# First attention units of a four-layer kernel on eight cores: first maxima together, first head pair by halves, fillers left out

**Trace summary.** The page is one execution under the profiler, slowest core; times in us unless marked ns, Lnnn a source line. Parts: engine busy times, 40 slices in busy tenths (PEclk is TensorE's granted clock), DMA queues, the critical chain, the costliest instruction groups (busy, mean ns, idle before and its releaser), DMA issues.

```text
span 270.7 us, 6082 instructions; the slowest of 8 cores (267.4 to 270.7 us)
## 1 busy us (share of the span) xinstructions
PE 248.2 (92%) x2111; PEld 194.9 (72%) x2111; DVE 199.4 (74%) x492; ACT 177.8 (66%) x507; POOL 107.1 (40%) x184
## 2 busy tenths in 40 slices
PE   2699999999999998999999989999999989898983
PEld 1277556575767575899998867987887878797862
DVE  3459788858678647986657776787787888878874
ACT  2052886676563617478948665778787889788870
POOL 4189922362202195996010000383053442617001
PEclk9979999999999999999999999999999999999999
DMA  6995000000025099600000000000000000000000
GB/s 141 207 297 127 4 1 0 2 0 1 2 73 241 15 327 285 277 2 0 0 4 0 2 2 1 2 0 2 0 4 4 0 2 4 0 4 0 2 1 22
DMA packets 2670, 13.93 MB, mean 51 GB/s; under 512 B 464, under 2 KB 816, under 8 KB 2224
## 3 DMA queue, kind: packets, MB, share of 16 engines
q1 hardware_dynamic: 2640, 13.54, 16.8%
HBM read 13.41 MB, written 0.13 MB: 50 GB/s over the span
## 4 chain that ended last, share of the span: by engine, by line
PE 67%; DVE 15%; ACT 7%; issue 5%; DMA 3%; POOL 1%; SPq 0%; POOLq 0%; DVEq 0%; ACTq 0%
PE ps L948 10%; PE ps L962 8%; PE ps L740 6%; PE ps L987 6%; PE ps L723 5%; PE ps L712 5%; PE ps L763 3%; PE ps L852 3%; DMA cst<-in_cst 3%; ACT pq L1311 2%; DVE r_nm L1686 2%; PE ps L833 2%; DVE w L1692 2%; PE ps L751 1%; DVE parts L1699 1%
## 5 line engine op out<-in xcount | busy, mean ns | idle before, releaser
L1311 ACT ACTIVATE pq<-ps,r_nm 128x256 f32<-128x256 f32 (+1 forms) x112 | 56.0, 512 | 4.9 <-DVE r_nm L1686 3.5
L1686 DVE TENSOR_REDUCE r_nm<-ps 128x2 f32<-128x512 f32 (+1 forms) x64 | 43.5, 684 | 9.1 <-PE ps L948 8.8
L948 PE MATMUL ps<-kpad,parts 128*128 128x256 f32 (+1 forms) x224 | 45.6, 321 | 0.2 <-issue 0.2
L962 PE MATMUL ps<-cst,pq 128*128 128x128 f32 x256 | 39.3, 276 | 5.9 <-DVE w L1692 4.9
L1199 ACT ACTIVATE pq<-ps,nm 128x508 f32<-128x508 f32 x32 | 21.9, 686 | 26.3 <-DVE nm L1514 26.2
L962 PEld LDWEIGHTS ps<-cst,pq 128*128 128x128 f32 x256 | 29.0, 141 | 11.3 <-issue 5.3
L948 PEld LDWEIGHTS ps<-kpad,parts 128*128 128x128 f32 x224 | 30.7, 189 | 3.1 <-issue 2.8
L550 POOL TENSOR_SCALAR kpad<-k_hi 32x256 fp32r<-32x256 f32 x40 | 16.1, 403 | 35.7 <-ACT k_hi L1338 32.8
L1317 ACT COPY w<-ps 128x512 f32<-128x512 f32 x32 | 18.9, 590 | 12.0 <-PE ps L962 11.4
L1692 DVE COPY w<-ps 128x512 f32<-128x512 f32 x32 | 21.9, 684 | 2.6 <-PE ps L962 2.6
L1311 ACT ACTIVATION_READ_ACCUMULATOR pq<-ps,r_nm 128x1 f32 x112 | 23.3, 208 | 0.0
(11 more groups left out here) (250 smaller groups left out, 546.7 us busy)
## 6 DMA issues: line engine op xcount, KB each, us to landing
raw<-in_raw SPq DMA_DIRECT2D x1, 3840.0 KB, 22.0
w<-in_w1T SPq DMA_DIRECT2D x1, 2048.0 KB, 8.3
w<-in_w2T SPq DMA_DIRECT2D x1, 2048.0 KB, 9.9
probs<-in_up SPq DMA_DIRECT2D x2, 512.0 KB, 11.1
w_kvc<-in_kc SPq DMA_DIRECT2D x1, 576.0 KB, 8.7
w_qo<-in_w_qo SPq DMA_DIRECT2D x1, 512.0 KB, 12.4
cst<-in_cst SPq DMA_DIRECT2D x1, 449.0 KB, 7.2
w_kvc<-in_w_kv SPq DMA_DIRECT2D x1, 384.0 KB, 12.2
```

Source lines behind the costliest of these rows:

```text
L948: last = mm(ps[:, score_bank(i, u), nk * n:nk * n + nk], qs[:, g, 128 * t:128 * t + 128], all_keys(r, part, 4 * g + j), start=(part == 0), ...
L962: last = pe.transpose(ps[:, 2 + u % 2, 128 * n:128 * n + 128], pq[:, at % 4, 128 * n:128 * n + 128], ident)
L1311: last = a.activation(pq[:, place % 4, nk * n:nk * n + nk], ps[:, score_bank(i, u), nk * n:nk * n + nk], ACT.Exp, bias=r_nm[:, t, h:h + 1] ...
L1686: v.tensor_reduce(r_nm[:, t, 4 * g + at[0]:4 * g + at[-1] + 1], ps[:, score_bank(i, u), :].rearrange("p (n k) -> p n k", n=len(at)), AX.X, ...
```

**Starting point.**

| what | us |
|---|---|
| median of three runs | 275.48 (273.5 to 304.73) |
| the profiled execution's own time | 272.54 |
| its span, on the slowest core | 270.7 |
| spans of the eight cores | 267.4 to 270.7 |
| busy on PE / DVE / ACT / POOL | 248.2 / 199.4 / 177.8 / 107.1 |

**Task.**

```python
x = x + tanh(g_xattn[0]) * L0_xattn(layernorm(x), ctx)   # 16 heads of 64, rank-32 additions on Wq, Wk, Wv, Wo
x = x + tanh(g_ffn[0])   * L0_ffn(layernorm(x))          # 8 experts, top 2
x = x + tanh(g_xattn[1]) * L1_xattn(layernorm(x), ctx)   # 8 heads of 16
x = x + tanh(g_ffn[1])   * L1_ffn(layernorm(x))          # 6 nodes of 8-head attention

# L0_xattn: 508 context rows for the main attention, the last 4 for a second one
q = x @ Wq + lora_q(x); k = org @ Wk + lora_k(org); v = org @ Wv + lora_v(org)
out = softmax(q @ k.T * SCALE) @ v + softmax(q @ (ipa @ Wk_ipa).T * SCALE) @ (ipa @ Wv_ipa)
return out @ Wo + bo + lora_o(out)
```

**Patch.**

- The job `q:1` (queries of the second head pair) goes on TensorE from before the first two scores to after them, into bank 7 instead of bank 2; the jobs of the units 0 to 3 (`v:0`, `lv:1`, `v:4`, `k:2`, `v:2`, `v:6`, `q:2`, `q:3`) each go about one unit later.
- VectorE takes the first two row maxima right behind the low parts of the first head pair. The low keys of pair 1, `lv:0`, `q:1`, `lk:1` and `lq:1` come behind them, spread over units 0 and 1.
- The low keys of pair 0 are made after each half of the high ones, and the low queries in two halves; the first scores wait for the first half.
- The second copy of the first query weights is written by VectorE, no more by ScalarE.
- 12 filler matmuls ahead of the first turn are left out.
- Two small scalings on VectorE and the tanh of the gates on ScalarE go from ahead of unit 0 to unit 3.

```diff
-FILL_FIRST = 12
-FIRST_JOBS = "lk:0 lq:0 lk:1 lq:1 x:0 k:0 q:0 k:1 q:1"
-NEXT_JOBS = "lv:0"
-FIRST_BANKS = (2, 3, 4, 5, 1, 0, 7, 6, 2, 3)
-FOLD_LATER = "lk:1 lq:1"
-JOBS_AT = {0: "v:0 lv:1 v:4 k:2", 1: "v:2", 2: "v:6", 3: "q:2 q:3", 5: "k:3", 7: "lo:0", 8: "lo:1", 9: "k:4",
+FIRST_JOBS = "lk:0 lq:0 lk:1 lq:1 x:0 k:0 q:0 k:1"
+NEXT_JOBS = "q:1 lv:0"
+FIRST_BANKS = (2, 3, 4, 5, 1, 0, 7, 6, 7, 3)
+DVE_AT = {0: "lv:0 q:1", 1: "lk:1 lq:1"}
+JOBS_AT = {1: "v:0 lv:1", 2: "v:4 k:2", 3: "v:2 v:6", 4: "q:2 q:3", 5: "k:3", 7: "lo:0", 8: "lo:1", 9: "k:4",
...
+def dve_at(w):
+    placed = [f for text in DVE_AT.values() for f in jobs_in(text)]
+    return jobs_in(DVE_AT.get(w, "")) + [f for f in jobs_at(w - 1) if f[0] not in BY_ACT and f not in placed]
...
@@ TensorE
-                    pe.wait_ge(*released(("lq", 0)))
+                    pe.wait_ge(*((Z["wq_twice"], 1) if n < ONCE else released(("lq", 0))))
                     pe.wait_ge(*released(("x", 0)))
-                    pe.wait_ge(Z["wq_doubled"], 1)
...
-                if h // 2 < ONCE:
+                if h == 0:
+                    pe.wait_ge(Z["first_lo"], 1)
+                elif h // 2 < ONCE:
                     pe.wait_ge(*released(("q", h // 2)))
...
-            keep_busy(7, FILL_FIRST)
...
@@ ScalarE
                         last = a.copy(k_st[rows, 2 * n + s, :], bank[rows, :])
+                        if n == 0 and s == 0:
+                            last.then_inc(Z["first_hi"], 1)
...
-                    act.wait_ge(*released(("lq", 0)))
-                    twice = wq_twice.rearrange("p (h o d) -> p h o d", o=2, d=DH0)
-                    a.copy(twice[:, :, 1, :], twice[:, :, 0, :]).then_inc(Z["wq_doubled"], 1)
...
                 exp0(w)
-            act.wait_ge(Z["in_csr"], 16)
-            a.activation(tanh_g[:], cst[:, C_GX:C_GX + 4], ACT.Tanh).then_inc(Z["gates_tanh"], 1)
+            job_part(("q", 1))
...
+                if w == 3:
+                    act.wait_ge(Z["in_csr"], 16)
+                    a.activation(tanh_g[:], cst[:, C_GX:C_GX + 4], ACT.Tanh).then_inc(Z["gates_tanh"], 1)
...
@@ VectorE
-                    v.scalar_tensor_tensor(twice[:, :, 0, :], heads(full[:, 0:c0]), down_all[:, L_ALPHA:L_ALPHA + 1],
-                                           heads(w[:, 0:c0]), ALU.mult, ALU.add)
+                    for o in range(2):
+                        ins = v.scalar_tensor_tensor(twice[:, :, o, :], heads(full[:, 0:c0]), down_all[:, L_ALPHA:L_ALPHA + 1],
+                                                     heads(w[:, 0:c0]), ALU.mult, ALU.add)
+                    ins.then_inc(Z["wq_twice"], 1)
...
-                dve.wait_ge(Z["hi_done"], with_hi(f))
+                if f == ("k", 0):
+                    dve.wait_ge(Z["first_hi"], 1)
+                else:
+                    dve.wait_ge(Z["hi_done"], with_hi(f))
...
+                if n == 0:
+                    for s in range(2):
+                        ins = v.scalar_tensor_tensor(q_lo[:, s, :], bank[:, N * s:N * s + N], SCALE0, q_hi[:, s, :].bitcast(F32),
+                                                     ALU.mult, ALU.subtract)
+                        if s == 0:
+                            ins.then_inc(Z["first_lo"], 1)
                     return ins
...
-            for f in DVE_FIRST:
+            for f in jobs_in("lk:0 lq:0 k:0 q:0"):
                 job_part(f)
             for w in range(LEAD0):
                 row_max(w)
-            for f in jobs_in(NEXT_JOBS) + jobs_in(FOLD_LATER):
-                job_part(f)
-            dve.wait_ge(Z["in_csr"], 16)
-            v.tensor_scalar(cst[:, C_XQ:C_XK], cst[:, C_XQ:C_XK], SCALE1, None, ALU.mult)
-            ...
+            job_part(("k", 1))
             for w in range(UNITS0):
                 if w % 2 == 0:
                     copy0_even(w)
                 if w + LEAD0 < UNITS0:
                     row_max(w + LEAD0)
-                for f in jobs_at(w - 1):
+                for f in dve_at(w):
                     job_part(f)
+                if w == 3:
+                    dve.wait_ge(Z["in_csr"], 16)
+                    v.tensor_scalar(cst[:, C_XQ:C_XK], cst[:, C_XQ:C_XK], SCALE1, None, ALU.mult)
+                    ...
```

More of the change, by code:

```diff
@@ L116 @@
 BY_ACT = ("v", "x")
-DVE_FIRST = [f for f in jobs_in(FIRST_JOBS) if f[0] not in BY_ACT and f not in jobs_in(FOLD_LATER)]
-DVE_JOBS = DVE_FIRST + jobs_in(NEXT_JOBS) + jobs_in(FOLD_LATER) + [f for w in range(UNITS0) for f in jobs_at(w) if f[0] not in BY_ACT]
+def dve_at(w):
+    placed = [f for text in DVE_AT.values() for f in jobs_in(text)]
+    return jobs_in(DVE_AT.get(w, "")) + [f for f in jobs_at(w - 1) if f[0] not in BY_ACT and f not in placed]
+DVE_JOBS = jobs_in("lk:0 lq:0 k:0 q:0 k:1") + [f for w in range(UNITS0) for f in dve_at(w)]
 ACT_JOBS = [f for f in JOBS if f[0] in BY_ACT]
@@ L337, in build @@
             "ipa_shifted ipa_exp ipa_probs ipa_T ipa_ready "
-            "wq_doubled q_doubled job_full hi_done job_act job_dve a_score a_max a_exp a_turned a_even a_odd a_inv_ready a_wide_done a_inv_full "
+            "wq_twice first_hi first_lo q_doubled job_full hi_done job_act job_dve a_score a_max a_exp a_turned a_even a_odd a_inv_ready a_wide_done a_inv_full "
             "pv_pair pair_out y_full logits_full w1_hi w1_lo x_hi x_lo gap_ready gap_exp h_full tanh_done hs_ready w2_done expert_done "
@@ L1447, in lo_part @@
                 bank = ps[:, job_bank(JOB[f]), :]
-                dve.wait_ge(Z["hi_done"], with_hi(f))
+                if f == ("k", 0):
+                    dve.wait_ge(Z["first_hi"], 1)
+                else:
+                    dve.wait_ge(Z["hi_done"], with_hi(f))
                 if kind == "k":
                     for s in range(2):
+                        if f == ("k", 0) and s == 1:
+                            dve.wait_ge(Z["hi_done"], with_hi(f))
                         rows, other = slice(64 * s, 64 * s + 64), slice(64 * (1 - s), 64 * (1 - s) + 64)
@@ L1460, in lo_part @@
                                                      q_hi[rows, 2 * n + s, :].bitcast(F32), ALU.mult, ALU.subtract)
+                    return ins
+                if n == 0:
[4 more added lines that the diff above has]
+                            ins.then_inc(Z["first_lo"], 1)
                     return ins
@@ L1549, in _ @@
                 row_max(w)
-            for f in jobs_in(NEXT_JOBS) + jobs_in(FOLD_LATER):
-                job_part(f)
-            dve.wait_ge(Z["in_csr"], 16)
-            v.tensor_scalar(cst[:, C_XQ:C_XK], cst[:, C_XQ:C_XK], SCALE1, None, ALU.mult)
-            ew_k = cst[:, C_EW:C_EW + 3 * NODES].rearrange("p (c n) -> p c n", n=3)[:, :, 1]
-            v.tensor_scalar(ew_k, ew_k, SCALE1, None, ALU.mult)
+            job_part(("k", 1))
             for w in range(UNITS0):
@@ L1560, in _ @@
                     row_max(w + LEAD0)
-                for f in jobs_at(w - 1):
+                for f in dve_at(w):
                     job_part(f)
+                if w == 3:
+                    dve.wait_ge(Z["in_csr"], 16)
+                    v.tensor_scalar(cst[:, C_XQ:C_XK], cst[:, C_XQ:C_XK], SCALE1, None, ALU.mult)
+                    ew_k = cst[:, C_EW:C_EW + 3 * NODES].rearrange("p (c n) -> p c n", n=3)[:, :, 1]
+                    v.tensor_scalar(ew_k, ew_k, SCALE1, None, ALU.mult)
                 j, rest = divmod(w, 4)
```

**Estimate beforehand.** TensorE was taken as the bound from 28 to 60 us, its earlier work waiting on VectorE. Gains of 0.3 to 0.4, 0.57 and about 0.3 us made 1.3: 275.5 to 274.2, stated as 273.9 us, range 271.6 to 276.0.

**After the run.** The kernel now needs 0.84% more time.

The changed kernel takes 275.28 us (median of 18 runs), the kernel before, on the same chips, 272.75 us (median of 18). In a few executions the cores of a die show a lower clock and the time is longer; the medians hold these too, and without them the ratio is 1.0084, with an interval of 1.0058 to 1.011: 0.84%, or 2.3 us, slower. The median of the three runs shown ahead of the prediction, 275.48 us, lies above what the longer series gives for the kernel before.

A forecast was written before the change was run, and what follows sets the result against it.

The forecast's parts named there:

- The first turn: Turn of unit 0: at about 19.75 us instead of 22.44, with `q:1` and pair 1's VectorE work off its way.
- The second turn: Turn of unit 1: needs bank 3, so waits for folding `lv:0`; about 23.0 us against 26.34, TensorE idle about 2 us.
- A gain of 1.3 us in all: Whole kernel: the early gains sum to 1.3 us, which the TensorE-bound units behind keep, from 275.5 to 274.2 us.
- 0.3 to 0.4 us at the second turn: Turn of unit 1: 3.3 us earlier less some 3.0 us of TensorE work that must be done later.
- the hole in which `v:2` waited for ScalarE: TensorE at 28.02 us: the hole of 0.57 us before `v:2` should close.
- the moved scalings and the evened order: Scalings moved behind unit 3, and jobs in evened order: another 0.3 us or so gained.
- The jobs moved one unit later: TensorE's early units: `v:0`, `lv:1`, `v:4`, `k:2`, some 3.0 us, still to be done later; no waiting loss counted.
- Half clock behind the new idle: TensorE after the new 2 us idle: half clock for some 3.3 us of dense work costs 1.7 us; kernel ends at 276.5.

**Why the prediction was wrong.**

The main cause of the 0.84% is TensorE's clock. The change opens a gap of 2.4 us in TensorE's work ahead of the second turn, and it leaves out the fillers. In seven of the eight cores of the profiled execution TensorE then ran 3.4 us at half clock (0.53 granted from 24 to 26 us on core 7), which cost 1.35 us by the sixth turn. With 9 fillers put into that gap, and nothing else changed, all eight cores needed 7.4 us from the second to the fifth turn instead of 9.06, and the time was 0.27% over the kernel before (interval -0.07% to 0.62%) instead of 0.84%. The smaller cause is 0.88 us of waiting for the late queries of the third head pair. With the gap filled and those queries made one unit earlier again, the time was that of the kernel before (ratio 1.0009, 0.9985 to 1.0034).

- The first turn was forecast 2.7 us earlier: right in its cause, 2.4 us in size. Counted from a core's first key matmul it came at 8.73 us before the change and at 6.30 after it, on cores at full clock.
- The second turn was forecast to wait for the folding `lv:0`, to come 3.3 us earlier and to have about 2 us of idle ahead of it: right in mechanism, 2.75 us and 2.4 us in size. With that folding moved ahead of the low keys, the second turn followed the first by 0.96 us instead of 3.53.
- A gain of 1.3 us in all was forecast: 0.3 to 0.4 us at the second turn, 0.57 from the hole in which `v:2` waited for ScalarE, and about 0.3 from the moved scalings and the evened order. This was wrong. At the sixth turn core 2, the one core of the changed kernel at full clock, stood at 20.53 us from its first key matmul, and so it did before the change. The hole of 0.57 us was core 7's, and not a part of the order on every core: from the second to the fifth turn cores 7, 4 and 6 of the kernel before needed 6.90, 6.69 and 6.48 us, core 2 only 6.21. On those three the two small scalings had taken VectorE 1.20 to 1.30 us, on core 2 0.23. I read the order from the slowest core alone. Moving the scalings gained nothing either: at unit 3 they took 1.1 to 2.3 us on every core that kept full clock up to there, in all runs of the new order.
- The jobs moved one unit later were put at no loss. This was wrong. `q:2` (the queries of the third head pair) was moved and `k:3` (the keys of the fourth), which takes its PSUM bank, was not; TensorE stood 0.86 us before `k:3` on core 2. With `k:3` put off too, only 0.34 us came back, since the scores of unit 8 then waited for the same low queries.
- Half clock behind the new idle was named as the other side, with 276.5 us. This is what happened. The step that failed is that the sum put the idle of about 2 us at no cost, and that I took half clock for the less likely case, although the trace before had shown half clock behind an idle of 2.09 us. The 1.7 us that I gave it was the 1.64 us measured up to the fifth turn; I had not seen that 0.29 of it comes back. That 275.28 us is under the 276.5, and inside the stated 271.6 to 276.0, is luck: the longer series puts the kernel before at 272.75 us and not at the 275.48 that I counted from. The forecast was 1.6 us less, and the measured change is 2.3 us more.

The Trainium skill says in "TensorE: Matmul & The Clock Gate", section "What's actually happening", that "the default state is throttled, and activity releases the throttle". The traces agree: the old order without its fillers idles 2.24 us on one core and then has half clock, and the new order with fillers keeps 1.00. The gap alone did not decide it, for some cores kept full clock behind the same gap: one of eight in the changed kernel, two in the old order without fillers.

**What to carry to other kernels.**

A filler is not dead weight because it computes nothing: before one is left out, look at how long the engine will now stand and what the trace shows behind a stand of that length. Read the order of work from several cores, some that kept full clock among them, and not from the slowest alone; and look at every core's clock. When a job goes one unit later, follow its buffer to the next job in it and its result to the first reader; here the buffer held TensorE up by 0.86 us, and with that job put off the first reader still waited 0.37 us.

**What was not expected of the hardware.**

Two scalings of four and six numbers a row, moved to unit 3, took VectorE up to 2.3 us together. With the folding `lv:0` moved ahead of the low keys, VectorE and GpSimd on core 7 show:

```profile
30.42 0.17 DVE L1579 TENSOR_SCALAR cst<-cst 128x4 f32<-128x4 f32 x1
30.49 2.19 DVE L1581 TENSOR_SCALAR cst<-cst 128x6 f32<-128x6 f32 x1
```

```profile
30.47 1.27 POOL L453 TENSOR_TENSOR c_k<-w_kvc,c_k 96x512 fp32r<-96x512 f32 x1
31.67 0.95 POOL L468 MEMSET c_v<- 128x1024 f32 x1
```

The same two in the kernel before, on core 2:

```profile
22.61 0.16 DVE L1553 TENSOR_SCALAR cst<-cst 128x4 f32<-128x4 f32 x1
22.68 0.16 DVE L1555 TENSOR_SCALAR cst<-cst 128x6 f32<-128x6 f32 x1
```

The longer one ends at 32.68 us, where GpSimd's second instruction ends (31.67 + 0.95 = 32.62), and that core needed 4.51 us from the sixth to the seventh turn against 3.61 on core 1, where the two took 1.30 us. The wait was there before the change too, on some cores: ahead of unit 0 the two took 0.23 us on core 2 and 1.30 on core 4. The Trainium skill, "SBUF — State Buffer", section "Who interferes with whom", says that VectorE and GpSimd share a pair of ports as an exclusive lock, and that `tensor_scalar` can be among the operations that want it; the rows agree, and the wait of core 7 lasted over two GpSimd instructions.

No run took the scalings away by themselves, so their share is read from a comparison of cores and not shown by a run. With the gap filled and the queries `q:2` and `q:3` made earlier, the sixth to the seventh turn took 2.9 us where the two took 1.1 us (cores 1 and 3), 3.3 us where they took 1.5 (cores 0 and 7), and 3.5 us where they took 1.7 (cores 2 and 5).
